# Attention scores of two heads in the two 64-row halves of TensorE, in three rounds instead of five units

### Which function is being tuned?

```python
def attn(x):                                   # x is layernorm(x) of the first result
    Q, K, V = heads(W_Q), heads(W_K), heads(W_V)          # (32, 16, 512, 16)
    scores = einsum('bhqd,bhkd->bhqk', Q, K) / 16 ** 0.5
    probs = softmax(scores + causal, axis=-1)
    out = einsum('bhqk,bhkd->bhqd', probs, V)
    return out @ W_o
def ffn(x):                                    # fp4_linear rounds x and w to FP4
    return fp4_linear(silu(fp4_linear(x, w_gate)) * fp4_linear(x, w_up), w_down)
x = x + 0.5 * ffn(layernorm(x))
x = x + attn(layernorm(x))
x = x + 0.5 * ffn(layernorm(x))
```

### What was edited?

The two heads of a pair lie in partitions 0 to 63 and 64 to 127 of `q_rows` and `k_rows`, 48 rows of parts each (the product of the low parts is left out) and, for S2, two rows of the maximum. Each score matmul of a head uses only its 64 partitions and writes its own bank, and the two heads' matmuls stand one behind the other. The mask is added in two matmuls per head, each with 64 rows of identity. Five units become three rounds, each over both banks of `s1` or `s2`; a round waits for the reader of the round before it. Maxima and exps read both banks in one instruction. The matmuls against the values (`values`) and the down product are placed anew between the rounds. The copies into `q_rows` and `k_rows` are split by head.

```diff
-S1_UNITS = [[(0, 3, 0)], [(0, 0, 0), (0, 2, 128)], [(0, 1, 0), (1, 1, 256)], [(1, 3, 0)], [(1, 0, 0), (1, 2, 128)]]
-S2_UNITS = [[(0, 0, 0)], [(0, 1, 0), (0, 3, 384)], [(0, 2, 0), (1, 2, 256)], [(1, 0, 0)], [(1, 1, 0), (1, 3, 384)]]
+S1_ROUNDS = [[(3, 0)], [(0, 0), (2, 128)], [(1, 0)]]
+S2_ROUNDS = [[(0, 0)], [(1, 0), (3, 384)], [(2, 0)]]
+PROBS_AT = {0: 0, 1: 512, 3: 896, 2: 1024}
+ROUNDS = 3
...
-    KR = 4 * DH + 4
+    PAIRS = HEADS // 2
+    K1, K2 = 3 * DH, 3 * DH + 2
...
-        q_rows = sb("q_rows", [KR, HEADS, SEQ], F16)
-        k_rows = sb("k_rows", [KR, HEADS, SEQ], F16)
+        q_rows = sb("q_rows", [P, PAIRS, SEQ], F16)
+        k_rows = sb("k_rows", [P, PAIRS, SEQ], F16)
-        probs = sb("probs", [P, 4, 5, SEQ])
+        probs = sb("probs", [P, 4, 2, PSPAN])
...
-        ident_bf = sb("ident_bf", [P, P], BF16)
         ident_16 = sb("ident_16", [P, P], F16)
+        ident_half = sb("ident_half", [P, 2, P], BF16)
...
-        g_bank = psum("g_bank", [P, 512])
-        u_bank = psum("u_bank", [P, 512])
+        s1 = psum("s1", [P, 2, 512])
+        s2 = psum("s2", [P, 2, 512])
         tra = psum("tra", [P, 512])
         trb = psum("trb", [P, 512])
         tra16, trb16 = (bank[:, :].bitcast(F16) for bank in (tra, trb))
         mix = psum("mix", [P, 512])
...
                 settle()
-                for r, part in enumerate(((0, 0, 1, 1), (0, 1, 0, 1))[a]):
-                    sp.dma_start((q_rows, k_rows)[a][DH * r:DH * (r + 1), 8 * half:8 * half + 8, :],
-                                 bounce[a, half].rearrange("(h d) l t -> l d h t", d=DH)[part]).then_inc(stacked[half], 16)
+                for r, part in enumerate(((0, 0, 1), (0, 1, 0))[a]):
+                    for c in range(2):
+                        at = 64 * c + DH * r
+                        sp.dma_start((q_rows, k_rows)[a][at:at + DH, 4 * half:4 * half + 4, :],
...
-                    for r, m in ((66, m_hi), (67, m_lo)):
-                        sp.dma_start(q_rows[r:r + 1, 2 * q:2 * q + 2, :].rearrange("o a (i t) -> o (a i) t", t=P),
-                                     m[:, :]).then_inc(m_rows, 16)
+                    for r, m in ((K1, m_hi), (K1 + 1, m_lo)):
+                        for a in range(2):
+                            sp.dma_start(q_rows[64 * a + r:64 * a + r + 1, q, :].rearrange("o (i t) -> o i t", t=P),
+                                         m[TILES * a:TILES * (a + 1), :]).then_inc(m_rows, 16)
...
+            lower, upper = slice(0, 64), slice(64, P)
+            shapes = [(ident[:, :], ALU.not_equal, 1.0, 0, -1, 1), (ident_16[:, :], ALU.not_equal, 1.0, 0, -1, 1)]
+            for rows in (lower, upper):
+                for c in range(2):
+                    shapes.append((ident_half[rows, c, :], ALU.not_equal, 1.0, 64 * c, -1, 1))
+                shapes.append((mask_q[rows, :], ALU.is_ge, -1e30, 0, -1, 1))
+                shapes.append((mask_k[rows, :], ALU.is_ge, -1e30, -64, 1, -1))
+            for n, (ap, compare, fill, base, along, across) in enumerate(shapes):
+                pool.affine_select(out=ap, in_=ap, compare_op=compare, fill=fill, base=base,
                                    pattern=[[along, P]], channel_multiplier=across).then_inc(drawn, 1)
                 pool.wait_ge(drawn, n + 1)
...
-            def s1_unit(st, u):
+            def s1_round(st, u):
 
                 q = (st.s - 1) % 8
-                bank = (s1_bank, u_bank)[u % 2]
                 if u == 0:
 
-                    pe.wait_ge(s1_max, (st.n("S1") * 5).value)
                     pe.wait_ge(h_done, (st.so_far("C") * NCH).value)
-                elif u >= 2:
-
-                    pe.wait_ge(s1_max, (st.n("S1") * 5 + (u - 1)).value)
-                for a, i, at in S1_UNITS[u]:
-                    hd = 2 * q + a
+                pe.wait_ge(s1_max, (st.n("S1") * ROUNDS + u).value)
+                for i, at in S1_ROUNDS[u]:
                     keys = (i + 1) * P
-                    pe.matmul(bank[:, at:at + keys], q_rows[0:66, hd, i * P:(i + 1) * P], k_rows[0:66, hd, 0:keys], start=True, stop=False)
-                    last = pe.matmul(bank[:, at + i * P:at + keys], ident_bf[:, :], mask_q[:, :], start=False, stop=True)
+                    for a in range(2):
+                        rows = slice(64 * a, 64 * a + K1)
+                        pe.matmul(s1[:, a, at:at + keys], q_rows[rows, q, i * P:(i + 1) * P], k_rows[rows, q, 0:keys], start=True, stop=False)
+                    for a in range(2):
+                        rows = slice(64 * a, 64 * a + 64)
+                        pe.matmul(s1[:, a, at + i * P:at + keys], ident_half[rows, 0, :], mask_q[rows, :], start=False, stop=False)
+                    for a in range(2):
+                        rows = slice(64 * a, 64 * a + 64)
+                        last = pe.matmul(s1[:, a, at + i * P + 64:at + keys], ident_half[rows, 1, :], mask_q[rows, 0:64], start=False, stop=True)
                 last.then_inc(s1_full, 1)
 
-            def s2_unit(st, u):
+            def s2_round(st, u):
 
                 q = (st.s - 2) % 8
-                bank = (s2_bank, g_bank)[u % 2]
                 if u == 0:
 
-                    pe.wait_ge(exp_done, (st.n("S2") * 5).value)
                     pe.wait_ge(silu_done, (st.so_far("C") * NCH).value)
-                elif u >= 2:
-
-                    pe.wait_ge(exp_done, (st.n("S2") * 5 + (u - 1)).value)
-                for a, jk, at in S2_UNITS[u]:
-                    hd = 2 * q + a
+                pe.wait_ge(exp_done, (st.n("S2") * ROUNDS + u).value)
+                for jk, at in S2_ROUNDS[u]:
                     qs = SEQ - jk * P
-                    pe.matmul(bank[:, at:at + qs], k_rows[0:KR, hd, jk * P:(jk + 1) * P], q_rows[0:KR, hd, jk * P:SEQ], start=True, stop=False)
-                    last = pe.matmul(bank[:, at:at + P], ident_bf[:, :], mask_k[:, :], start=False, stop=True)
+                    for a in range(2):
+                        rows = slice(64 * a, 64 * a + K2)
+                        last = pe.matmul(s2[:, a, at:at + qs], k_rows[rows, q, jk * P:(jk + 1) * P], q_rows[rows, q, jk * P:SEQ], start=True, stop=False)
+                    for a in range(2):
+                        rows = slice(64 * a, 64 * a + 64)
+                        pe.matmul(s2[:, a, at:at + 64], ident_half[rows, 0, :], mask_k[rows, 64:P], start=False, stop=False)
+                    for a in range(2):
+                        rows = slice(64 * a, 64 * a + 64)
+                        last = pe.matmul(s2[:, a, at:at + P], ident_half[rows, 1, :], mask_k[rows, :], start=False, stop=True)
                 last.then_inc(s2_full, 1)
...
 
-                        pe.wait_ge(exp_done, (st.n("S2") * 5 + (4 + u)).value)
-                    products((g_bank, s2_bank)[u][:, 0:CH], lambda c, a, k: zT[:, n % 2, c, a, :],
+                        pe.wait_ge(exp_done, (st.n("S2") * ROUNDS + ROUNDS).value)
-                    products((u_bank, s1_bank)[u][:, 0:CH], lambda c, a, k: zT[:, n % 2, c, a, :],
+                        pe.wait_ge(s1_max, (st.n("S1") * ROUNDS + ROUNDS).value)
+                    products(s1[:, u, 0:CH], lambda c, a, k: zT[:, n % 2, c, a, :],
...
                 for c in range(4):
                     slot = (2 * k4 + c // 2) % 4
-                    unit, at = next((u, at) for u in range(5) for a, jj, at in S2_UNITS[u] if (a, jj) == (c % 2, jk))
+                    at = PROBS_AT[jk]
                     last = pe.matmul(pv_bank[VW * c:VW * (c + 1), jk * P:SEQ], v_aug[:, par, jk, 4 * k4 + c, :],
-                                     probs[:, slot, unit, at:at + SEQ - jk * P], start=(jk == 0), stop=(jk == TILES - 1))
+                                     probs[:, slot, c % 2, at:at + SEQ - jk * P], start=(jk == 0), stop=(jk == TILES - 1))
...
                     products(mix[:, 0:D], lambda c, a, k: oT[:, st.number("OP") % 2, c, a, :], lambda c, b, k: wo_p[:, c, b, :], KD).then_inc(mix_full, 1)
+                values(st, 1)
                 by_query(st, 1)
-                values(st, 1)
                 by_key(st, 1)
                 values(st, 2)
-                by_query(st, 2)
-                by_key(st, 2)
                 values(st, 3)
-                by_query(st, 3)
                 if st.has("OT"):
 
                     pe.wait_ge(pv_taken, (st.n("OT") + 1).value)
...
                     pe.wait_ge(z_ready, ((st.n("B") + 1) * 2).value)
                     turn_parts(st, "B", "tra", z_parts[:, st.number("B") % 2, :, :], range(KD))
-                by_key(st, 3)
-                down(st, 0, 2)
-                by_query(st, 4)
-                by_key(st, 4)
-                down(st, 2, KF)
+                by_query(st, 2)
+                by_key(st, 2)
+                down(st, 0, KF)
...
 
-                    pe.wait_ge(s1_max, (st.n("S1") * 5 + 5).value)
+                    pe.wait_ge(s1_max, (st.n("S1") * ROUNDS + ROUNDS).value)
                     pe.wait_ge(trb_free, st.n("trb", "M").value)
```

(76 more changed lines are left out.)

### What did one profiled run look like?

One profiled execution on the slowest core, in us unless ns is written; L12 is line 12 of the kernel. 1 busy time (PEld: TensorE's weight loads), 2 busy tenths in 40 slices (PEclk: granted clock), 3 DMA queues, 4 the chain that ended last, 5 costly groups with the idle time before them and its releaser, 6 DMA issues.

```text
span 4327.2 us, 99674 instructions
## 1 busy us (share of the span) xinstructions
PE 3723.6 (86%) x30756; PEld 2360.9 (55%) x30756; DVE 3614.5 (84%) x10322; ACT 2843.9 (66%) x4652; POOL 1930.9 (45%) x2326
## 2 busy tenths in 40 slices
PE   1688988989889898888999898898989989889886
PEld 0345555555555555555555555555555555555553
DVE  6668888888888888888888888888888888888875
ACT  2356666766667666666767676676666777676663
POOL 2324444444444444444444444444444444444423
PEclk9789999999999999999999999999999999999997
DMA  1111111111111111111111111111111111111110
GB/s 35 30 31 32 31 33 40 39 39 25 40 24 39 40 39 32 31 31 34 39 39 39 26 39 24 40 39 39 26 37 25 39 39 40 33 32 34 24 37 9
DMA packets 140813, 145.43 MB, mean 34 GB/s; under 512 B 22880, under 2 KB 123616, under 8 KB 140256
## 3 DMA queue, kind: packets, MB, share of 16 engines
q1 hardware_dynamic: 140256, 138.55, 14.5%
HBM read 87.10 MB, written 50.33 MB: 32 GB/s over the span
## 4 chain that ended last, share of the span: by engine, by line
PE 62%; DVE 12%; issue 11%; ACT 9%; POOL 4%; DMA 1%; DVEq 1%; ACTq 0%; SPq 0%; POOLq 0%
PE mix L675 12%; PE pv_bank L658 7%; PE mix L539 7%; PE g_bank L539 5%; PE s_bank L539 4%; PE s_bank L559 4%; PE s_bank L577 4%; PE trb L594 3%; PE tra L594 2%; PE g_bank L577 2%; PE u_bank L559 2%; PE u_bank L539 2%; ACT hT L789 2%; DVE s_max L997 2%; PE s_bank L578 1%
## 5 line engine op out<-in xcount | busy, mean ns | idle before, releaser
L997 DVE TENSOR_REDUCE s_max<-s_bank 128x1 f32<-128x256 f32 (+3 forms) x1280 | 559.2, 470 | 103.8 <-PE s_bank L560 98.6
L675 PE MATMUL mix<-wd_p,hT 128*128 128x256 f16 (+1 forms) x4608 | 633.3, 279 | 6.4 <-ACT hT L789 3.4
L483 POOL TENSOR_TENSOR rstd<-mean_var,cst 128x1 f32<-128x1 f32 x384 | 146.7, 382 | 1033.6 <-DVE mean_var L1099 887.6
L784 ACT ACTIVATE probs<-s_bank,cst 128x512 f32<-128x512 f32 x768 | 533.4, 695 | 102.3 <-PE s_bank L578 99.7
L675 PEld LDWEIGHTS mix<-wd_p,hT 128*128 128x128 f16 (+1 forms) x4608 | 415.3, 99 | 146.4 <-issue 60.4
L997 DVE TENSOR_REDUCE s_max<-u_bank 128x1 f32<-128x128 f32 (+2 forms) x768 | 368.6, 508 | 147.1 <-PE u_bank L560 146.6
L502 POOL TENSOR_TENSOR h_scaled<-h,h_rec 128x704 f32<-128x704 f32 x256 | 354.7, 1386 | 272.5 <-DVE h_rec L1062 271.8
L559 PE MATMUL s_bank<-k_rows,q_rows 66*128 66x256 f16 (+3 forms) x1280 | 349.2, 314 | 127.7 <-DVE h L1011 69.6
L490 POOL TENSOR_TENSOR h_parts<-h_q,h_mul_hi 128x704 f16<-128x704 f16 x256 | 364.1, 1422 | 203.6 <-DVE h_mul_lo L1130 203.6
L490 POOL TENSOR_TENSOR z_parts<-z_q,z_mul_hi 128x256 f16<-128x256 f16 x256 | 157.5, 615 | 576.1 <-DVE z_mul_lo L1047 576.1
L658 PE MATMUL pv_bank<-probs,v_aug 128*32 128x512 f32 (+3 forms) x4096 | 386.1, 449 | 32.2 <-issue 32.2
(11 more groups left out here) (199 smaller groups left out, 9995.6 us busy)
## 6 DMA issues: line engine op xcount, KB each, us to landing
q_rows<-bounce SPq DMA_DIRECT2D x256, 128.0 KB, 3.7
k_rows<-bounce SPq DMA_DIRECT2D x256, 128.0 KB, 3.7
x_in<-in_L_attn_x_dram SPq DMA_DIRECT2D x128, 128.0 KB, 2.0
bounce<-q_parts SPq DMA_DIRECT2D x64, 256.0 KB, 2.1
bounce<-k_parts SPq DMA_DIRECT2D x64, 256.0 KB, 2.1
out_dram<-y_out SPq DMA_DIRECT2D x128, 128.0 KB, 2.3
q_rows<-m_hi SPq DMA_DIRECT2D x256, 2.0 KB
q_rows<-m_lo SPq DMA_DIRECT2D x256, 2.0 KB
```

The lines of the kernel that those rows point to most:

```text
L675: last = pe.matmul(mix[:, 0:D], hT[0:f_rows[c], n % 2, c, a, :], wd_p[0:f_rows[c], c, b, :], start=(c == 0 and p == 0), stop=(c == KF - 1 ...
L784: act.activation(probs[:, q % 4, u, :], (s2_bank, g_bank)[u % 2][:, :], ACT.Exp, scale=score_mul).then_inc(exp_done, 1)
L997: last = dve.tensor_reduce(s_max[:, n % 2, TILES * a + i:TILES * a + i + 1], (s1_bank, u_bank)[u % 2][:, at:at + (i + 1) * P], X_AXIS, ALU ...
```

### How long did it take before?

| | |
|---|---|
| time, median of 3 runs | 4326.84 us (4325.94 to 4328.22) |
| profiled execution, its span | 4327.2 us |
| PE busy | 3723.6 us (86%), 30756 matmuls |
| DVE busy | 3614.5 us (84%) |
| ACT busy | 2843.9 us (66%) |
| POOL busy | 1930.9 us (45%) |
| chain that ended last | PE 62%, DVE 12%, issue 11%, ACT 9%, POOL 4% |
| busy in 16 steps, 2000 to 2258 us | PE 231.37, DVE 222.54, ACT 178.47 us; mean granted PE clock 0.95 |

### What did the forecast say?

No one engine alone was taken to bound it: the chain of waits alternates between TensorE steps and steps through ScalarE. A mean saving of 0.3 us over 256 steps, 77 us, gave 4250 us, range 4140 to 4400.

### What happened to the run time?

The edit cost 3.0% of the run time.

The changed kernel takes 4460.3 us (median; 4442.04 to 4469.18), the kernel before 4327.12: 3.05% slower, ratio 1.0305 with a 95% interval of 1.0283 to 1.0328. The first lines are of the changed kernel's page.

The account below looks back on a forecast made before the run.

Parts of the forecast that it names:

- strongest way to the other side: Score rounds: lost bank alternation makes TensorE wait for maximum and exp every step, 0.4 us beyond savings; 4430; slower at 0.29.
- TensorE: 1.1 us a step forecast: Scores and masks of both passes: side-by-side halves cut score columns from 2.2 to 1.1 us, masks staying about 1.0.
- ScalarE: 0.55 forecast: Exps: five of 694 ns become two of about 1.11 us and one of 0.69, saving 0.55 us a step.
- VectorE: 0.64 forecast: Maxima: four wide ones replace eight, at about 1.03 ns a column and 0.16 fixed, saving 0.64 us a step.
- In steps where TensorE is the chain I expect 0.5 to 0.7 saved: Steps whose chain of waits lies on TensorE save 0.5 to 0.7 us; steps on the ScalarE chain gain nothing.
- the mean of 0.3 us a step gained: Mean over 256 steps of TensorE-chain and ScalarE-chain steps: 0.3 us each, 77 us in all, so 4250.
- the lost alternation of banks: Score rounds: without two alternating banks, each round waits until the one before it is drained.

### Why was the prediction wrong?

The prediction was 4250 us (4140 to 4400), faster at 0.64; measured were 4460.3 against 4327.1. Its strongest way to the other side, 4430 by TensorE's waits for maxima and exps, had the right sign, but these waits are the smaller part: score matmuls waited 21.7 us in all for maxima before and 48.0 after, and 33.5 and 66.4 for exps.

- **What the engines save** was forecast about right. TensorE: 1.1 us a step forecast, about 0.9 measured (3.63 to 2.70 us of scores and masks). ScalarE: 0.55 forecast, 0.56 measured (892.6 to 750.5 us of exps over 256 steps). VectorE: 0.64 forecast, 0.44 measured (927.8 to 815.9 us of maxima); the forecast priced all old maxima by a line through two sizes, 3.9 us a step, where they took 3.6.
- **The step that failed** is "In steps where TensorE is the chain I expect 0.5 to 0.7 saved", and with it the mean of 0.3 us a step gained. The steps became 0.54 us longer in the mean: of a sequence's eight steps one became 0.84 us shorter, one stayed the same and six became 0.1 to 2.2 us longer. The chain of waits had named TensorE for 62% of the time; in the changed kernel TensorE has 36% of it, and the way through VectorE and GpSimd, which the sum left out, decides. When the two heads' matmuls were issued one head after the other, TensorE spent about 0.3 us a step more on scores and the kernel took 4450.6 us, no more than the changed one: so that third of what TensorE saves had become silence.
- **The main cause of the loss is VectorE's late chain, and through it TensorE's clock.** The second unit's maxima took 0.84 us for one head, the second round's take 1.37 for two, and VectorE stands idle for their scores 258.4 us in all instead of 126.7. They stand in VectorE's program ahead of the short chain to `h_rec`, reciprocals for which GpSimd's 1.39 us product waits (271.8 us of waiting before, 527.4 after), and `h_rec` ended 0.8 to 3.1 us later in the step. With only these maxima moved behind that chain, `h_rec` was as early as before and the changed kernel took 4323.3 us, 137 less and level with the kernel before. The same move made the kernel before slower, 4436.4 us: its TensorE then waited 95.7 us for the second bank, and the VectorE instruction behind the maxima, `h_mul`, fell into GpSimd's product (240 to 874 ns each). The order had fitted five units and not three rounds. The prediction counted how long the wider reads take, and never asked what stands behind them in VectorE's own order.
- **The clock multiplies it.** In one step the normalised tile `z` started 0.06 us behind a GpSimd product instead of 0.15 ahead of one, took 1.45 us instead of 0.40, and TensorE stood still 2.25 us for what VectorE does next. Behind that silence it ran at half clock (six matmuls 2.74 us instead of 1.47). Mean granted clock: 0.940 before, 0.909 after. With matmuls that nobody reads in the silences the changed kernel took 4308.9 us and the kernel before 4259.5: 151 and 67 us less, so 84 of the 133 us go when the silences are filled and 49 remain. The 84 are not the clock's alone, as the filling also cut the steps with a held-up `z` from 24 to 3. The prediction took all TensorE times at full clock.
- **What the change is worth by itself** is about nothing: with maxima moved and silences filled it took 4247.7 us, 12 below the kernel before with its silences filled, and the intervals of the two ratios (0.9801 to 0.9834 and 0.9828 to 0.9861) overlap.
- **Left open:** how much of the remaining TensorE waiting comes from the lost alternation of banks alone. TensorE's waits for the row of the maximum (`q_rows<-m_lo`) rose from 8.5 to 48.9 us, perhaps because four copies now bring it in place of two, and those for the key rows (`k_rows<-bounce`) from 32.6 to 54.2. None of these waits, nor those for exps, was taken away in a run.

### What carries over to other kernels?

When instructions are merged into wider ones, look in each engine's own program at what stands behind the wide one, and try the chains that another engine waits for ahead of it; an order tuned for narrow pieces must be looked at anew. Then look at what the move pushes into the other engine's work: the same move gained 137 us here and cost 111 there. Time saved on TensorE can become silence where another engine is as late, and silence can cost clock as well; price it by running both kernels with extra matmuls, whose results nobody reads, put into the waits.

### What did the runs show of the hardware?

- A small VectorE instruction can take several times its time beside GpSimd. `h_mul_hi` (128x44) takes 204 ns before and 557 ns on average after the change, where it falls into GpSimd's 1.39 us product; `z` takes 0.40 us when it starts 0.15 us ahead of such a product and 1.45 when it starts 0.06 us behind. With the maxima moved they are back at 201 and 413 ns. In the kernel before with its maxima moved, `h_mul` (128x44) went from 240 to 874 ns; it is held to 0.04 us behind the product's end. The Trainium skill, SBUF — State Buffer, section "Who interferes with whom", says that VectorE's two-port modes, which `tensor_scalar` can enter, and GpSimd share one port pair as an exclusive lock that the first to start holds for its whole instruction; by that rule, these numbers agree.
- The same step of the same program lasts 15.7 us or 17.3 to 19.7 within one run, by 0.2 us in that race and by the silence and the clock that follow.
- Matmuls that nobody reads, put into TensorE's silences, made both kernels faster, the kernel before by 1.55% (4326.3 to 4259.5 us) and the changed one from 4460.3 to 4308.9.
